# Edge sums over segments of eight tiles, with the one-hot stationary and the messages moving

## The chip, the cores and the metric

The kernel runs on one core of a Trainium2 chip. The metric is the device time of one execution in microseconds. A core has TensorE (PE; its weight loads are listed as PEld), VectorE (DVE), ScalarE (ACT), GpSimd (POOL) and SyncE (SP, here an issuer of DMAs). Each runs its own instructions in order, and they wait for one another at semaphores.

## The reference

Two layers of a graph network over 1250 nodes of 512 features and 21250 edges, which come sorted by their target node `dst`. Layer 0 (relational) is not touched. Layer 1, in short, for `h` the normalised rows of `x`:

```
mish(z) = z * tanh(softplus(z))
edge_feat = concat([h[src], h[dst], edge_attr])        # 21250 x (512 + 512 + 64)
hid       = mish(edge_feat @ W1 + b1)
messages  = mish(hid @ W2 + b2)                        # 21250 x 512
agg       = segment_sum(messages, dst, 1250)           # the edge sums
u         = mish(concat([h, agg]) @ W3 + b3)
y         = h + u @ W4 + b4
out       = x + (y - mean) * rsqrt(var + eps) * gamma + beta
```

## The kernel before, in words

The edges are padded to 168 tiles of 128 edges; four tiles make a group, so there are 42 groups. The stages follow one another with a barrier between them: layer 0, the node products (`node_products`: `h @ W1` by nodes, rows written to HBM), the edge stage (`edge_mlp`), the node MLP (`node_mlp`).

In the edge stage each engine runs a program written out by hand: `step(i, d, j)` for one group `d`, with parts of the groups d-2 to d+3 in it. Steps 3 to 38 are a hardware loop with two steps in its body; the steps ahead of it and behind it are written out. `there(j, x)` says whether group j+x exists. The order on an engine is that of the calls in `step`. A group's way: GpSimd gathers rows into `X` (L1306); TensorE adds edge attributes and node rows in PSUM `pz1` (`edge_products`, L1004 and L1008); VectorE adds these to `X` (`preactivation`, L1183); ScalarE computes mish as sigmoid (L1102), arctangent (L1111) and sine (L1115), and VectorE multiplies (`times`, L1187); TensorE transposes (L1016); ScalarE writes `h_hi` from PSUM (`hi_part`, L1122) and VectorE the remainder `h_lo` (L1192); TensorE makes the hidden products, 12 fp32r matmuls per tile (L1026); VectorE adds the bias (L1200); the same mish on `X2` into `U2` (sigmoid L1107) gives the messages.

The edge sums: since the edges are sorted, the targets of a tile lie within a window of 16 nodes. Per tile VectorE makes a one-hot of 128 edges x 16 nodes (L1207). TensorE multiplies, in plain fp32, four chunks of 128 message features as stationary operand with the one-hot as moving operand (`window_products`, L1033), which gives features x nodes in PSUM `pg`, two buffers. VectorE adds the 128 x 4 x 16 result to `aggt` (features x nodes in SBUF) at a column that it reads into a register (`sum_up`, L1212). An edge product of tile k may start when VectorE has added tile k-2 of its PSUM half to `X` (`z1_at`). A second branch, `general`, serves graphs whose tiles don't fit the windows; it isn't taken with these inputs.

In the node MLP SP loads `w3` (four DMAs, L1487) and, once two chunks of its low parts are made, `w4` (L1490). `x1`, the rows of x, stays in SBUF from layer 0 to the end; GpSimd adds beta to it tile by tile (L1610), between its subtractions for the inputs (L1604).

## Time and profile before

| what | us |
|---|---|
| median of 3 runs (lowest, highest) | 1523.96 (1523.03, 1525.76) |
| the profiled execution | 1523.84 |
| its span | 1522.1 |
| TensorE busy | 1371.9 (90%) |
| VectorE busy | 1008.7 (66%) |
| ScalarE busy | 878.8 (58%) |
| GpSimd busy | 496.3 (33%) |

The edge stage lies roughly between 580 and 1386 us of the span, the node MLP behind 1388. A row of the timeline gives the start, the length and what ran; matmul ends are modelled, so the distance between two starts says more of TensorE's pace than a length does. Tile names stand without numbers: `U` is U1 or U2, `pz` is pz1 or pz2, `X` is X or X2, `w_hi` is w2_hi or another weight's.

### The profile page before, as it was taken

What the parts mean: (1) busy time and instruction counts of PE and PEld (TensorE: products, weight loads), DVE (VectorE), ACT (ScalarE), POOL (GpSimd) and SP (SyncE); (2) the same over time, 40 slices, a digit from 0 to 9 for tenths busy, and PEclk for the clock granted to TensorE, in tenths of its full rate; (3) what the DMA queues carried; (4) which work ended last, traced back from release to release, by engine and by line L of the source; (5) the groups of instructions that cost most, each with busy time, mean ns of one, the idle gap of its engine ahead of it and who ended that gap; (6) DMA issues with size and microseconds to landing.
All of it is one profiled execution on the core that took longest, in us unless ns stands there. A gap on an engine that the chain in (4) does not pass through costs nothing. (4 is left out here: it accounts for less than half of the span.)

```text
span 1522.1 us, 23572 instructions
## 1 busy us (share of the span) xinstructions
PE 1371.9 (90%) x7408; PEld 1148.3 (75%) x7408; DVE 1008.7 (66%) x1851; ACT 878.8 (58%) x777; POOL 496.3 (33%) x517
## 2 busy tenths in 40 slices
PE   4888888999998794899999999999999999995994
PEld 2777776777776572788888888888888888884773
DVE  7777776444444763677777777777777777752346
ACT  8100000333332323788888888888888888883551
POOL 2677775310000005333333333333333333202520
PEclk9999999999999795999999999999999999995997
DMA  5677775222221545333333333323333323203002
GB/s 147 184 206 206 205 219 171 63 79 73 77 77 49 166 127 152 95 88 94 86 88 89 96 93 97 86 86 89 86 93 87 88 86 92 55 1 111 0 1 67
DMA packets 65612, 154.40 MB, mean 101 GB/s; under 512 B 12874, under 2 KB 13426, under 8 KB 65562
## 3 DMA queue, kind: packets, MB, share of 16 engines
q0 software_dynamic: 26880, 88.10, 20.3%
q1 hardware_dynamic: 37586, 64.50, 14.8%
q10 hardware_dynamic: 1096, 1.20, 0.3%
q8 instruction: 23, 0.38, 0.1%
q14 instruction: 27, 0.22, 0.0%
HBM read 140.89 MB, written 12.87 MB: 101 GB/s over the span
## 5 line engine op out<-in xcount | busy, mean ns | idle before, releaser
L1306 POOL DMA_INDIRECT X<-xa_rows,src_idx x168 | 162.1, 965 | 543.0 <-DVE U L1187 424.2
L1026 PE MATMUL pz<-w_hi,h_hi 128*128 128x512 f32 x672 | 272.2, 405 | 0.0
L1026 PE MATMUL pz<-w_hi,h_lo 128*128 128x512 f32 x672 | 263.5, 392 | 0.0
L1026 PE MATMUL pz<-w_lo,h_hi 128*128 128x512 f32 x672 | 262.6, 391 | 0.0
L411 ACT ACTIVATE wb_hi<-coef 128x512 fp32r<-128x512 f32 x64 | 40.5, 633 | 355.2 <-PEq L468 210.2
L292 PE MATMUL l_ps<-S,rows 128*128 128x128 f32 x1344 | 186.3, 286 | 31.1 <-DMA rows<-h_rows,src_idx 15.9
L292 PEld LDWEIGHTS l_ps<-S,rows 128*128 128x128 f32 x1344 | 163.8, 194 | 53.5 <-issue 43.5
L1187 DVE TENSOR_TENSOR U<-U,X 128x2048 f32<-128x2048 f32 x84 | 191.8, 2284 | 6.9 <-ACT U L1115 6.2
L1033 PEld LDWEIGHTS pg<-one,U 128*128 128x128 f32 x1344 | 173.8, 198 | 17.1 <-DVE U L1187 6.5
L286 POOL DMA_INDIRECT rows<-h_rows,src_idx x168 | 163.1, 971 | 58.3 <-PE l_ps L292 32.5
L1033 PE MATMUL pg<-one,U 128*128 128x16 f32 x1344 | 164.8, 260 | 6.3 <-DVE U L1187 6.3
L1115 ACT ACTIVATE U<-U,quarter 128x2048 f32<-128x2048 f32 x84 | 168.4, 2005 | 0.5
L1192 DVE TENSOR_TENSOR h_lo<-pt,h_hi 128x512 fp32r<-128x512 f32 x168 | 115.8, 689 | 77.2 <-ACT h_hi L1122 56.5
L1200 DVE TENSOR_TENSOR X<-pz,b2b 128x512 f32<-128x512 f32 x168 | 115.0, 685 | 76.1 <-PE pz L1026 75.5
L1111 ACT ACTIVATE U<-U 128x2048 f32<-128x2048 f32 x84 | 159.7, 1902 | 0.1
L1122 ACT ACTIVATE h_hi<-pt 128x512 fp32r<-128x512 f32 x168 | 98.7, 587 | 98.8 <-PE pz L1026 52.2
L306 DVE TENSOR_TENSOR G<-G,l_ps 128x512 f32 x168 | 115.4, 687 | 58.4 <-PE l_ps L292 50.9
L1026 PEld LDWEIGHTS pz<-w_hi,h_lo 128*128 128x128 f32 x672 | 126.3, 188 | 29.3
L1026 PEld LDWEIGHTS pz<-w_lo,h_hi 128*128 128x128 f32 x672 | 126.9, 189 | 24.9
L1026 PEld LDWEIGHTS pz<-w_hi,h_hi 128*128 128x128 f32 x672 | 126.7, 189 | 24.9 <-DVE h_lo L1192 0.4
L479 PE MATMUL l_ps<-wb_hi,g_hi 128*125 128x512 f32 x320 | 128.4, 401 | 4.4 <-DVE g_lo L664 3.5
L661 DVE TENSOR_TENSOR wb_lo<-coef,wb_hi 128x512 fp32r<-128x512 f32 x64 | 45.6, 713 | 123.3 <-ACT wb_hi L411 123.3
(165 smaller groups left out, 2349.1 us busy)
## 6 DMA issues: line engine op xcount, KB each, us to landing
coef<-in_bases SPq DMA_DIRECT2D x64, 256.0 KB, 2.6
ea<-in_edge_attr SPq DMA_DIRECT2D x84, 128.0 KB, 2.7
wx<-xb_parts SPq DMA_DIRECT2D x168, 64.0 KB, 1.8
xb_parts<-parts_b SPq DMA_DIRECT2D x10, 448.0 KB
rows<-h_rows,src_idx POOLq DMA_INDIRECT x168, 3.7
dst_b<-in_dst_e SPq DMA_DIRECT2D x42, 64.0 KB, 2.4
X<-xa_rows,src_idx POOLq DMA_INDIRECT x168, 3.7
x<-in_x SPq DMA_DIRECT2D x5, 448.0 KB
```

Of the source, the lines that this page charges most:

```text
L286: eng.indirect_dma_start(rows[:, q, :], None, h0_rows, bass.IndirectOffsetOnAxis(ap=src_idx[:, t:t + 1], axis=0))\
L292: mm = eng.matmul(ps[:, bank, c * NB * WN:(c + 1) * NB * WN], rows[:, q, c * P:(c + 1) * P], S[:, q, :, :].rearrange("p b n -> p (b n)"), ...
L306: return eng.tensor_tensor(window, window, ps[:, bank, :].rearrange("p (m n) -> p m n", n=WN), ALU.add)
L479: mm = eng.matmul(b_ps[0:NP, k, :], a[:, s, cols], w[:, s, :], start=(m == 0 and n == 0), stop=(m == pieces - 1 and n == 2))
L1026: mm = eng.matmul(pz2[:, k % 2, :], part[:, k % 2, c * P:(c + 1) * P], w[:, c, :], start=(n == 0), stop=(n == 3 * KC - 1))
L1033: mm = eng.matmul(pg[:, k % 2, c * WN:(c + 1) * WN], U2[:, s, k * D + c * P:k * D + (c + 1) * P], one[:, s, k, :], start=True, stop=True)
L1111: eng.activation(u[:, d % 2, :], u[:, d % 2, :], ACT.Arctan).then_inc(done, 1)
L1115: eng.activation(u[:, d % 2, :], u[:, d % 2, :], ACT.Sin, bias=quarter[:, :], scale=-2.0)\
L1187: eng.tensor_tensor(u[:, d % 2, :], u[:, d % 2, :], z[:, d % 2, :], ALU.mult)\
L1192: eng.tensor_tensor(h_lo[:, k % 2, :], pt[:, k % 2, :], h_hi[:, k % 2, :].bitcast(F32), ALU.subtract).then_inc(lo_at, 1)
L1200: eng.tensor_tensor(X2[:, d % 2, k * D:(k + 1) * D], pz2[:, k % 2, :], b2b[:, :], ALU.add)\
L1306: eng.indirect_dma_start(X[:, s, k * D:(k + 1) * D], None, xa_rows, bass.IndirectOffsetOnAxis(ap=src_idx[:, t:t + 1], axis=0))\
```

## The change

Eight tiles (two groups) make a segment; there are 21. Segment s owns a window of 128 columns of a wider `aggt` (1328 columns, 32 of them ahead of node 0), beginning at 60 s. Per tile VectorE makes a one-hot of 128 edges x 128 nodes in fp32. TensorE takes the one-hot as stationary operand and the tile's messages, 512 columns in plain fp32, as moving operand, and accumulates the eight tiles of a segment in one PSUM bank (`pg[:, 0]`, nodes x features). ScalarE copies the finished bank to SBUF (`segment_out`), TensorE transposes the copy in four pieces into the other bank (`segment_back`), and VectorE adds these to `aggt` (`segment_add`). The first sum of a segment waits for the copy of the segment before. The check for the general branch is made once more in the node products, for windows of 128.

`U2` now lies in the cells of `x1`. SP writes `x1` to HBM in the node products, reads it back in the node MLP ahead of `w4`, and GpSimd adds beta behind all its subtractions. On VectorE the register loads and the `sum_up` calls go from the step, the one-hots stand behind the second preactivation, and `segment_add` at the end of even steps. In the diff stand, in this order: the placement of x1 and `aggt`, the writes of x1 (SP), the tiles of the edge stage, TensorE, ScalarE, VectorE, and the node MLP on SP and GpSimd.

```diff
-        x1 = sbuf(whole, "x1", [NP, NT, D])
+        x1_cells = sbuf(whole, "x1", [P, NT, D])
+        x1 = x1_cells[0:NP, :, :]
...
-            aggt = sbuf(st, "aggt", [P, KC, NPAD])
+            aggt = sbuf(st, "aggt", [P, KC, AGG])
...
+            for t in range(0, NT, 2):
+                for own in NP_CUTS:
+                    eng.dma_start(x1_v[own, t:t + 2, :], x1[own, t:t + 2, :]).then_inc(pad_out, 16)
...
+    one = sbuf(st, "one", [P, 2, TG, P])
+    SG = sbuf(st, "SG", [P, D])
-    U2 = sbuf(st, "U2", [P, 2, GF])
+    U2 = x1_cells[:, 0:2 * TG, :].rearrange("p (s k) f -> p s (k f)", s=2)
-    one = sbuf(st, "one", [P, 2, TG, WN])
...
-        def window_products(s, k):
+        def sum_products(i, d, k):
+            t = tile(i, d, k)
+            first = grp(0, d) % 2 == 0 and k == 0
+            last = grp(0, d) % 2 == 1 and k == TG - 1
+            eng.wait_ge(one_at, t + 1)
+            if k == 0:
+                eng.wait_ge(msg, grp(i, d) + 1)
+            if first:
+                wait(eng, seg_sb, segment(i, d))
+            eng.matmul(pg[:, 0, :], one[:, d % 2, k, :], U2[:, d % 2, k * D:(k + 1) * D], start=first,
+                       stop=last).then_inc(sum_mm, 1)
+
+        def turn_back(done):
             for c in range(KC):
-                mm = eng.matmul(pg[:, k % 2, c * WN:(c + 1) * WN], U2[:, s, k * D + c * P:k * D + (c + 1) * P],
-                                one[:, s, k, :], start=True, stop=True)
-            return mm
+                mm = eng.transpose(pg[:, 1, c * P:(c + 1) * P], SG[:, c * P:(c + 1) * P], ident[:, :])
+            mm.then_inc(done, 1)
+
+        def segment_back(i, d):
+            eng.wait_ge(seg_sb, segment(i, d) + 1)
+            wait(eng, seg_at, segment(i, d))
+            turn_back(seg_t)
...
             if there(j, 0):
                 hidden_products(i, d, 1)
+            if there(j, -3) and d % 2 == 0:
+                segment_back(i, d - 3)
             if there(j, -2):
                 sum_products(i, d - 2, 0)
...
+        def segment_out(i, d):
+            eng.wait_ge(sum_mm, tile(i, d, TG))
+            wait(eng, seg_t, segment(i, d))
+            eng.activation(SG[:, :], pg[:, 0, :], ACT.Identity).then_inc(seg_sb, 1)
...
         def step(i, d, j):
+            if there(j, -3) and d % 2 == 0:
+                segment_out(i, d - 3)
             if there(j, -2):
                 arc(U2, i, d - 2, sig2, arc2)
...
+        def one_hot(i, d, k):
+            t = tile(i, d, k)
+            wait(eng, sum_mm, tile(i, d - 2, k) + 1)
+            eng.tensor_scalar(one[:, d % 2, k, :], iota_e[:, :], seg_rel[:, bass.ds(t, 1)], None,
+                              ALU.is_equal).then_inc(one_at, 1)
...
+        def segment_add(i, d):
+            eng.wait_ge(seg_t, segment(i, d) + 1)
+            add_columns(bass.ds(segment(i, d) * SEG_STEP, P)).then_inc(seg_at, 1)
...
+            for t in range(0, NT, 2):
+                for own in NP_CUTS:
+                    eng.dma_start(x1[own, t:t + 2, :], x1_v[own, t:t + 2, :]).then_inc(x1_back, 16)
             eng.wait_ge(w_lo_at, 2)
             eng.dma_start(raw[:, 0:KC, :], w4.rearrange("(c p) n -> p c n", p=P)).then_inc(w4_in, 16)
...
-                if t == 0:
-                    eng.wait_ge(rows_in[3], 32)
+            eng.wait_ge(rows_in, 128)
+            eng.wait_ge(x1_back, 16 * NT)
+            for t in range(NT):
                 eng.tensor_tensor(x1[:, t, :], x1[:, t, :], rows[:, 3, :], ALU.add).then_inc(f1, 1)
```

The order on ScalarE, in the second step of the loop's body (an even step). Before, around the start of the step: sigmoid of X, `h_hi` of tile 0, arctangent of U2, `h_hi` of tile 1, sine.

```order
L1102 ACTIVATE U<-X 128x2048
L1120 REGISTER_ALU
L1122 ACTIVATE h_hi<-pt 128x512
L1110 REGISTER_ALU
L1111 ACTIVATE U<-U 128x2048
...
L1122 ACTIVATE h_hi<-pt 128x512
L1115 ACT_TABLE_LOAD
L1115 ACTIVATE U<-U,quarter 128x2048
```

The same place in the changed kernel (`x` is U2 in the cells of x1, `SG` the copy of the segment's sums):

```order
L1177 ACTIVATE U<-X 128x2048
L1200 REGISTER_ALU
L1202 ACTIVATE h_hi<-pt 128x512
L1185 REGISTER_ALU
L1187 ACTIVATE SG<-pg 128x512
L1190 REGISTER_ALU
L1191 ACTIVATE x<-x 128x2048
...
L1202 ACTIVATE h_hi<-pt 128x512
L1195 ACT_TABLE_LOAD
L1195 ACTIVATE x<-x,quarter 128x2048
```

One instruction, L1187, stands between `h_hi` of tile 0 and the arctangent; all others keep their order. On TensorE, in the same step, from the last matmul of a hidden product to the next edge product, before:

```order
L1026 MATMUL pz<-w_hi,h_lo 128x512
L1039 REGISTER_ALU
L1042 REGISTER_ALU
L1033 MATMUL pg<-one,U 128x16 x4
...
L1033 MATMUL pg<-one,U 128x16 x4
L1000 ISA
...
L1004 MATMUL pz<-wc_hi,ea_hl 128x512
```

and in the changed kernel:

```order
L1084 MATMUL pz<-w_hi,h_lo 128x512
L1107 REGISTER_ALU
L1103 MATMUL pg<-ident,SG 128x128 x4
L1093 REGISTER_ALU
L1095 REGISTER_ALU
L1098 MATMUL pg<-x,one 128x512
L1093 REGISTER_ALU
L1098 MATMUL pg<-x,one 128x512
...
L1062 MATMUL pz<-wc_hi,ea_hl 128x512
```

Four transposes of the copy come in ahead of the two tiles' sums, and each tile's four calls are one. On SP, in the node MLP, the changed kernel issues ten reads of x1 (five pairs like the two here) between w3 and w4; before, L1490 follows L1487 directly.

```order
L1562 DMA raw<-in_w 128x2x512 x4
L1566 DMA x<-x_rows 112x2x512
L1566 DMA x<-x_rows 13x2x512
...
L1568 DMA raw<-in_w 128x4x512
L1572 DMA out<-x 112x512
```

The reads wait for nothing, so they enter the queue behind w3 and ahead of w4.

## Rows read from the trace of the kernel before

**Rows 1.** The page: busy us (share of the span) xinstructions of TensorE.

```profile
PE 1371.9 (90%) x7408; PEld 1148.3 (75%) x7408; DVE 1008.7 (66%) x1851; ACT 878.8 (58%) x777; POOL 496.3 (33%) x517
```

**Rows 2.** Stretches: us, sum, busy PE, PEld, DVE, ACT, POOL; PEclk, DMA, GB/s.

```profile
700.00:900.00 200.00, 200.00 (x1146) 172.17 (x1145) 156.24 (x288) 175.46 (x133) 69.47 (x77) 1.00 0.32 90
```

**Rows 3.** Timeline, one step, TensorE: start us, us, engine line op out<-in xcount.

```profile
1003.94 0.39 PE L1026 MATMUL pz<-w_hi,h_lo 128*128 128x512 f32 x1
...
1004.17 0.96 PE L1033 MATMUL pg<-one,U 128*128 128x16 f32 x8
...
1004.97 0.49 PE L1026 MATMUL pz<-w_hi,h_hi 128*128 128x512 f32 x1
...
1005.30 0.40 PE L1026 MATMUL pz<-w_lo,h_hi 128*128 128x512 f32 x1
...
1007.84 0.39 PE L1004 MATMUL pz<-wc_hi,ea_hl 128*128 128x512 f32 x1
...
1009.21 0.60 PE L1016 MATMUL pt<-ident,U 128*128 128x128 f32 x4
...
1009.56 0.48 PE L1026 MATMUL pz<-w_hi,h_hi 128*128 128x512 f32 x1
```

**Rows 4.** The page's costliest groups, plain fp32 products: xcount | busy, mean | idle.

```profile
L292 PE MATMUL l_ps<-S,rows 128*128 128x128 f32 x1344 | 186.3, 286 | 31.1 <-DMA rows<-h_rows,src_idx 15.9
...
L1033 PE MATMUL pg<-one,U 128*128 128x16 f32 x1344 | 164.8, 260 | 6.3 <-DVE U L1187 6.3
```

**Rows 5.** Timeline, the same step, ScalarE and VectorE [idle before <-releaser].

```profile
1001.22 1.91 ACT L1111 ACTIVATE U<-U 128x2048 f32<-128x2048 f32 x1
...
1004.42 0.60 ACT L1122 ACTIVATE h_hi<-pt 128x512 fp32r<-128x512 f32 x1 [1.30 <-PE pz L1026]
...
1005.96 0.69 DVE L1192 TENSOR_TENSOR h_lo<-pt,h_hi 128x512 fp32r<-128x512 f32 x1 [0.34 <-issue]
...
1006.57 1.27 DVE L1183 TENSOR_TENSOR X<-X,pz 128x512 f32<-128x512 f32 x2
...
1009.38 2.28 DVE L1187 TENSOR_TENSOR U<-U,X 128x2048 f32<-128x2048 f32 x1
```

**Rows 6.** Timeline, the node sums of layer 0, TensorE, a stretch without a pause.

```profile
59.80 4.38 PE L292 MATMUL l_ps<-S,rows 128*128 128x128 f32 x36
```

**Rows 7.** Timeline, the end of the edge stage, ScalarE, VectorE and TensorE.

```profile
1356.80 1.91 ACT L1111 ACTIVATE U<-U 128x2048 f32<-128x2048 f32 x1
...
1364.87 1.28 ACT L1107 ACT_TABLE_LOAD   x1 [2.85 <-PE pg L1033]
...
1371.33 2.00 ACT L1115 ACTIVATE U<-U,quarter 128x2048 f32<-128x2048 f32 x1
...
1375.76 2.29 DVE L1187 TENSOR_TENSOR U<-U,X 128x2048 f32<-128x2048 f32 x1 [0.56 <-issue]
...
1378.10 7.01 PE L1033 MATMUL pg<-one,U 128*128 128x16 f32 x32 [3.27 <-DVE U L1187]
```

**Rows 8.** Timeline, the node products ahead of the edge stage, VectorE.

```profile
519.87 0.69 DVE L781 COPY rows_a<-ab_ps 125x512 f32<-125x512 f32 x1 [1.84 <-PE ab_ps L890]
```

**Rows 9.** DMA, 1394 to 1407 us in 40 equal slices: GB/s.

```profile
GB/s 391 384 372 340 353 315 303 290 284 321 347 296 309 284 321 309 321 328 252 284 321 328 384 397 384 391 384 303 170 101 38 0 0 0 0 0 0 0 0 0
```

**Rows 10.** Timeline, the first turns of the node MLP (L1569 and L1654: w4).

```profile
1407.07 1.90 ACT L1569 ACTIVATE w_hi<-raw 128x2048 fp32r<-128x2048 f32 x1
...
1409.01 3.07 DVE L1654 TENSOR_TENSOR w_lo<-raw,w_hi 128x2048 fp32r<-128x2048 f32 x1 [4.72 <-ACT w_hi L1569]
...
1411.99 1.28 DVE L1664 TENSOR_TENSOR Z<-p,rows 125x512 f32<-125x512 f32 x2
...
1414.80 1.06 ACT L1576 ACTIVATE U<-Z 125x1024 f32<-125x1024 f32 x1
...
1419.45 1.22 DVE L1667 TENSOR_TENSOR U<-U,Z 125x1024 f32<-125x1024 f32 x1 [6.18 <-ACT U L1581]
...
1423.31 1.02 PE L1520 MATMUL pt<-ident,U 125*128 125x125 f32 x8
```

More of the change, by code:

```diff
@@ L46 @@
 BR = ED
+SEG = 2 * TG
+SEG_STEP = 60
+SEG_PAD = 32
+AGG = SEG_STEP * (T // SEG - 1) + P
+AGG_WINDOWS = -(-N // P)
 ROWS = 8
@@ L363, in _ @@
             with eng.Else():
-                gathers(eng, w_mm, WINDOWS)
+                gathers(eng, mm_done, WINDOWS)
             eng.wait_ge(bias_in, 32)
@@ L988, in steps, with segment @@
             step(0, j, j)
+    def segment(i, d):
+        return i + d // 2
     def there(j, d):
@@ L1040, in sum_products @@
             t = tile(i, d, k)
-            if not general:
-                eng.wait_ge(one_at, t + 1)
-                eng.wait_ge(sum_at, t + 1)
-                window_products(d % 2, k).then_inc(sum_mm, 1)
-            else:
-                carry()
-                with eng.Fori(0, WINDOWS, 1) as w:
-                    eng.wait_ge(g_one, t * WINDOWS + w + 1)
-                    window_products(d % 2, k).then_inc(g_mm, 1)
+            carry()
+            with eng.Fori(0, AGG_WINDOWS, 1) as w:
+                n = t * AGG_WINDOWS + w
+                eng.wait_ge(one_at, n + 1)
+                eng.matmul(pg[:, 0, :], one_g[:, :], U2[:, d % 2, k * D:(k + 1) * D], start=True,
+                           stop=True).then_inc(sum_mm, 1)
+                eng.wait_ge(seg_sb, n + 1)
+                turn_back(seg_t)
         def plain_step(i, d, j):
@@ L1092, in step @@
                 transposes(i, d + 1, 3)
-        steps(eng, plain_step if general else step, -3, GROUPS + 1)
+        steps(eng, plain_step if general else step, -3, GROUPS + 2)
     def act_program(eng, general):
@@ L1155, in step @@
                 hi_part(i, d + 1, 0)
-        steps(eng, plain_step if general else step, -2, GROUPS + 1)
+        steps(eng, plain_step if general else step, -2, GROUPS + 2)
     def dve_program(eng, general):
-        starts = [eng.alloc_register(f"l1_start{general}{k}") for k in range(TG)]
         eng.memset(quarter[:, :], HALF_PI).then_inc(quarter_at, 1)
@@ L1201, in second_preactivation @@
                 .then_inc(z2_at, 1)
-        def one_hots(i, d):
-            wait(eng, sum_mm, tile(i, d - 1, 0))
-            for k in range(TG):
-                t = tile(i, d, k)
-                eng.tensor_scalar(one[:, d % 2, k, :], iota[:, :], dst_rel[:, bass.ds(t, 1)],
-                                  None, ALU.is_equal).then_inc(one_at, 1)
-        def add_window(k, base):
-            window = aggt[:, :, bass.ds(base, WN)]
-            return eng.tensor_tensor(window, window,
-                                     pg[:, k % 2, 0:KC * WN].rearrange("p (c n) -> p c n", c=KC),
+        def one_hot(i, d, k):
[3 more added lines that the diff above has]
+                              ALU.is_equal).then_inc(one_at, 1)
@@ L1214, in add_window, with add_columns, window_adds @@
+        def add_columns(col):
+            window = aggt[:, :, col]
+            return eng.tensor_tensor(window, window, pg[:, 1, :].rearrange("p (c n) -> p c n", c=KC),
                                      ALU.add)
[L1216 removed]
+        def segment_add(i, d):
+            eng.wait_ge(seg_t, segment(i, d) + 1)
+            add_columns(bass.ds(segment(i, d) * SEG_STEP, P)).then_inc(seg_at, 1)
+        def window_adds(i, d, k):
             t = tile(i, d, k)
[L1218 to L1237 removed]
@@ new lines, in window_adds @@
+            eng.wait_ge(seg_at, t * AGG_WINDOWS + 1)
+            eng.tensor_copy(node[:, :], dst_idx[:, bass.ds(t, 1)]).then_inc(g_node, 1)
+            with eng.Fori(0, AGG_WINDOWS, 1) as w:
+                n = t * AGG_WINDOWS + w
+                eng.wait_ge(g_node, n + t + 1)
+                eng.tensor_scalar(one_g[:, :], iota_e[:, :], node[:, :], None,
+                                  ALU.is_equal).then_inc(one_at, 1)
+                eng.wait_ge(one_at, n + 1)
+                eng.tensor_scalar(node[:, :], node[:, :], -float(P), None, ALU.add)\
+                    .then_inc(g_node, 1)
+                eng.wait_ge(sum_mm, n + 1)
+                eng.tensor_copy(SG[:, :], pg[:, 0, :]).then_inc(seg_sb, 1)
+                eng.wait_ge(seg_t, n + 1)
+                add_columns(bass.ds(SEG_PAD + w * P, P)).then_inc(seg_at, 1)
@@ L1239, in plain_step @@
+            if k == TG - 1:
+                eng.sem_inc(summed, TG)
         def plain_step(i, d, j):
@@ L1249, in plain_step @@
                 for k in range(TG):
-                    sum_up(i, d, k)
+                    window_adds(i, d, k)
         def step(i, d, j):
-            if there(j, -2):
-                eng.reg_load(starts, dst_row[0:1, bass.ds(tile(i, d - 2, 0), TG)])
             if there(j, 0):
@@ L1259, in step @@
                 preactivation(i, d + 2, 1)
+            if there(j, -1):
+                for k in range(TG):
+                    one_hot(i, d - 1, k)
             if there(j, 3):
@@ L1270, in step @@
                 second_preactivation(i, d, 0)
-            if there(j, -2):
-                sum_up(i, d - 2, 0)
             if there(j, 1):
@@ L1283, in step @@
                 lo_part(i, d + 1, 0)
-            if there(j, -1):
-                one_hots(i, d - 1)
             if there(j, 0):
                 second_preactivation(i, d, 3)
-            if there(j, -2):
-                sum_up(i, d - 2, 2)
-                sum_up(i, d - 2, 3)
-        eng.sem_inc(g_at if general else sum_at, 1 if general else 2)
-        steps(eng, plain_step if general else step, -4, GROUPS + 1)
+            if there(j, -3) and d % 2 == 0:
+                segment_add(i, d - 3)
+        if general:
+            eng.sem_inc(seg_at, 1)
+        steps(eng, plain_step if general else step, -4, GROUPS + 2)
     def pool_program(eng, general):
-        carry = carrier(eng, pool_turns)
         xb_rows = xb_parts.rearrange("n h f -> n (h f)")
@@ L1443, in node_mlp @@
     in_lo_at = sem(st, "in_lo_at")
-    rows_in = [sem(st, f"rows5_in{n}") for n in range(4)]
+    rows_in = sem(st, "rows5_in")
     eps_at = sem(st, "eps2_at")
@@ L1655, in _ @@
                               ALU.subtract).then_inc(w_lo_at, 1)
-            for n in range(4):
-                eng.wait_ge(rows_in[n], 32)
+            eng.wait_ge(rows_in, 128)
             for g, tiles in enumerate(turns):
```

158 lines of the change are left out of this document (90 added, 68 removed).

## The prediction

> **What bounds the kernel now.** I read the busy shares first: TensorE is busy 90% of the span [rows 1]. That is an average over stages, so next the table of stretches: from 700 to 900 us, in the middle of the edge stage, TensorE is busy 200.00 of 200.00 us at a granted clock of 1.00 (the level of 2.4 GHz), VectorE 156 us, ScalarE 175 us [rows 2]. In this stage a microsecond of TensorE's work is a microsecond of the time, and ScalarE, with 88%, has little room. Then the timeline of one step, TensorE first. A hidden product is twelve fp32r matmuls of 512 columns that start 0.23 us apart (1003.94, then 1004.17). The edge sums of one tile begin at 1004.17; the next hidden product starts at 1004.97, and its second matmul at 1005.30, 0.33 behind the first where 0.23 is the pace [rows 3]. So one tile's sums cost 0.80 + 0.10 = 0.90 us. The groups of the page say what they are: L1033 stands 1344 times, two instructions for each of 168 x 4 calls, and so does L292, the other product of plain fp32 operands [rows 4]. Last, ScalarE and VectorE in the same step [rows 5]: they run just ahead of TensorE, and the place at which they meet it decides the change.
>
> **The sums on TensorE.** Removed: per tile eight instructions with 16 moving columns, 0.90 us. Added: one call per tile, as plain fp32 two instructions, each with 512 moving columns. No row shows this shape. From below: two at the pace of the fp32r matmuls, 2 x 0.23 = 0.46 us. From above: 36 of the L292 products with 128 columns take 4.38 us, (4.38 - 0.29)/35 = 0.117 us apart [rows 6]; four times as many columns give 2 x 4 x 0.117 = 0.94 us. That spacing could also be the weight load's, since the sums with 16 columns are 0.80/8 = 0.10 us apart, so the upper end is not proved. I take 0.92, near the row of the same operands: 0.117 for 128 columns is twice the fp32r pace of 0.23/4 = 0.058, and 2 x 2 x 0.23 = 0.92. The change of the sums is 168 x (0.92 - 0.90) = +3.4 us; at the lower end it would be 168 x (0.46 - 0.90) = -74 us.
>
> The Trainium skill, page "FP8 and Floating Point Precision", section "TensorE Precision Notes", says that true fp32 makes four passes through the array, one for each pairing of high and low halves. By that rule the lower end is out and the sum keeps its +3.4; the spacing of 0.117 us agrees with two passes per instruction, but it does not exclude one pass under a weight load.
>
> **The turning back.** Added: 21 times four transposes of 128 columns. Those of L1016 take from 1009.21 to 1009.56, 0.35 us [rows 3], and the 0.09 by which the fp32r matmul behind them is late: 0.44 x 21 = 9.2 us. TensorE never pauses in this stretch, so all of it counts.
>
> **The wait on ScalarE.** Removed with nothing gained: VectorE's four window additions per group and its register loads; VectorE has 44 us free of 200 [rows 2], and its wider one-hots (128 columns instead of 16) and one addition per segment fit there. Added, and the main term: ScalarE copies the segment's sums out of PSUM first in every even step, ahead of the arctangent of U2. That copy waits for the last sums of the segment, which TensorE ends late in the step before. In the trace the arctangent runs at 1001.22 and the cast of h_hi at 1004.42, during the very time in which ScalarE now has to wait [rows 5]. By hand: the last sums end 0.92 + 0.16 after 1004.17, at 1005.25 (a matmul's end lies 0.39 - 0.23 = 0.16 behind its slot); ScalarE starts 0.09 later (1004.33 to 1004.42 for h_hi); the copy, like the PSUM read of h_hi, 0.60; the arctangent 1.91; h_hi 0.60; then VectorE's h_lo 0.69 and the first addition to X, half of 1.27 [rows 5]. That adds up to 1009.8, or about 1009.6 with the overlap of about 0.1 us between neighbours on one engine (the second addition of the pair starts before the first has ended). TensorE's next work behind the hidden product is the edge product of tile 2 (L1004 at 1007.84 [rows 3]), which needs this addition's PSUM half free. It is now at 1007.86 and waits 1.75 us (1.5 to 1.95). Queued behind it on TensorE is everything: transposes, the next hidden product, the sums. Even steps that have all of this are those of groups 4, 6, ..., 38: 18 x 1.75 = 31.5 us. Behind h_hi the sine is late too: before, VectorE's product of the messages began 4.96 us after h_hi did (1004.42 to 1009.38); with h_hi at 1007.75 it ends at 1012.7 + 2.28 = 1015.0, against sums that want it at 1014.6 (the hidden product starts at 1009.56 + 0.02 + 1.75, takes 12 x 0.23 + 0.10, the turning back 0.4). Up to 0.5 us more per segment, 9 us; I count 0 and keep it for the range. The copy itself is 0.3 us per group on ScalarE, inside its 25 us free of 200.
>
> **The end of the edge stage.** There, the arctangent of group 40 runs at 1356.80, long before its sigmoid of group 41, which waits 2.85 us for TensorE's sums and loads its table at 1364.87 [rows 7]. Now the copy of group 39's segment stands before that arctangent: copy 0.60, arctangent 1.91, table load 1.28 (as at 1364.87) and sine 2.00 push the sigmoid by 5.8 us. Of this 2.4 is covered, because VectorE began the last product only at 1375.76, 2.4 us after the sine was ready, held by window additions that no longer exist. The last four tiles' sums (7.01 us for 32 instructions at the low clock [rows 7]) keep their length: 0.22 us per instruction before, and now 4 tiles x 4 x 512 columns at 1.2 GHz, 6.8 us. Then come a last copy, transposes (0.44 at twice the length) and addition, 0.6 + 0.9 + 0.7, in place of one short window addition: +2.0. Together 3.4 + 2.0 = +5.4, say 5.6 with the waits between.
>
> **x1 out and in.** Messages now lie where x1 lay, so x1 is written to HBM before the stage (2.56 MB) and read back after it. The writes are ten more issues on SP in a stretch where VectorE waits 1.84 us for TensorE in a tile [rows 8]; the few small segment operations on VectorE sit in that same wait. Cost 0; without the cover about 2 us. The reads stand on SP ahead of w4. From 1394 on the queues move about 325 GB/s [rows 9], so 2.56 MB takes 7.9 us. The queues fall silent near 1404, with w4 in, but ScalarE casts it (L1569) only at 1407.07 [rows 10], so 3.0 is slack: the cast comes 4.9 later, at 1412.0, ends 1.90 later, w4_lo takes 3.07 to 1417.0, the two additions for Z 1.28 to 1418.3. From the sigmoid at 1414.80 to the end of the product at 1420.67 were 5.87 us; now that is 1424.2, where TensorE wanted the product at 1423.31: 0.9, and some half a microsecond for what w4 holds up on ScalarE beside it. Cost 1.5 us (0 to 8). GpSimd's additions to x1, now behind all its subtractions, are needed only at the end and cost 0.
>
> **Sum.** 3.4 + 9.2 + 31.5 + 5.6 + 1.5 = 51.2 us. The profiled execution took 1523.84 us (span 1522.1), 0.12 under the median of 1523.96: 1523.84 + 51.2 = **1575 us**.
>
> **Rivals.** (a) ScalarE catches up: it idles 1.30 us before h_hi [rows 5], and more in each step, and if that room carries the copy, TensorE never waits. For it: 25 us free of 200. Against it: the wait has a fixed place, before the idle time and not in it. Time 1523.84 + 3.4 + 9.2 + 5.6 + 1.5 = 1544. (b) The other side, faster: the fp32 instruction streams its 512 columns in one pass, so a tile's sums cost 0.46. Place: all 168 tiles; price -74 in place of +3.4: 1523.84 + 51.2 - 77.4 = 1498, or more, up to about 1515, where ScalarE's 88% and the gathers hold the step. It decides as soon as a tile costs under 0.90 - 47.8/168 = 0.62 us. For it: no row excludes it. Against it: the spacing of L292, exactly double the fp32r pace. (c) The delay goes round: VectorE's product of the hidden rows comes late, GpSimd's gathers start later, and the odd steps wait as well, besides the 9 us of late messages: another 10 to 25 us, 1585 to 1600. For it: GpSimd waits on that very product. Against it: the odd steps have no copy, and ScalarE regains its idle time there. (d) The segments don't fit and the branch for general graphs runs. A segment of 1024 edges spans 1024 x 1250/21250 = 60.2 nodes, the step is 60 and there are 32 nodes of margin before the segment, so this hardly can be; with ten windows per tile it would add milliseconds.
>
> **Numbers.** Forecast 70%, by itself 1560 to 1590; (a) 12%; (b) 6%; (c) 11%; (d) 1%. The range 1545 to 1597 takes in half of (a) and most of (c), and an upper sum of 0.94 per tile (+3.4). A measurement can tell about 0.2%, 3 us, from no change. Only (b) is faster: 0.06; same 0.02, out of the lower end of (a), if the end stages cost less than counted; the rest, 0.92, is slower.
>
> **What would show it.** In the middle of the stage TensorE should no longer be busy 200 of 200: about 1.75 us idle in every second step, before the L1062 edge product, released by VectorE's addition to X; ScalarE's copy should wait 4 us for TensorE. The new sums should stand 336 times at about 0.46 us between starts. The two steps of a segment should take 8 x 0.02 + 0.44 + 1.75 = 2.35 us more than two steps now. If TensorE stays full and the time is near 1544, the wait was the wrong step; if the fp32 instructions start 0.23 us apart, the price of the sums was.

## The result and the profile after

The changed kernel takes 1583.23 us (median; 1582.22 to 1584.73), the kernel before 1523.49 in the same comparison: a ratio of 1.0392, 95% interval 1.0374 to 1.0410, or 59.7 us more. The forecast was 1575, in a range from 1545 to 1597.

The page of the changed kernel, busy time of the engines, to be held against [rows 1]:

```profile
PE 1394.7 (88%) x6485; PEld 1067.1 (67%) x6485; DVE 1007.4 (64%) x1714; ACT 888.8 (56%) x798; POOL 496.5 (31%) x519
```

TensorE has 923 matmuls fewer and is busy 23 us longer. The middle of the edge stage, in the columns of [rows 2]:

```profile
700.00:900.00 200.00, 192.49 (x848) 142.43 (x847) 144.96 (x239) 167.07 (x130) 63.88 (x71) 1.00 0.29 83
```

TensorE was busy 200.00 of 200 us; now 7.5 us are missing, and VectorE and ScalarE are busy for less of the time than before as well. No engine is full, so the engines wait for one another. The waits from 750 to 1350 us (engine, line, waited for: us in total, times, longest) show where:

```profile
ACT SG L1187 <- PE pg L1098: 63.7, 16, 4.0
PEld pz L1062 <- DVE X L1264: 30.9, 16, 1.9
PE pz L1062 <- DVE X L1264: 23.9, 16, 1.5
...
PEld pg L1098 <- DVE x L1268: 2.0, 8, 0.4
```

ScalarE's copy (L1187) waits 4.0 us for the sums, once in each of 16 segments, and as often TensorE's edge product (L1062) waits for VectorE's addition to X. One of these places on the timelines, ScalarE, VectorE, TensorE:

```profile
1029.76 0.60 ACT L1187 ACTIVATE SG<-pg 128x512 f32<-128x512 f32 x1 [3.98 <-PE pg L1098]
1030.25 1.91 ACT L1191 ACTIVATE x<-x 128x2048 f32<-128x2048 f32 x1
1032.06 0.58 ACT L1202 ACTIVATE h_hi<-pt 128x512 fp32r<-128x512 f32 x1
...
1032.68 0.69 DVE L1273 TENSOR_TENSOR h_lo<-pt,h_hi 128x512 fp32r<-128x512 f32 x1 [3.08 <-ACT h_hi L1202]
1033.28 1.28 DVE L1264 TENSOR_TENSOR X<-X,pz 128x512 f32<-128x512 f32 x2
...
1032.13 0.40 PE L1084 MATMUL pz<-w_hi,h_lo 128*128 128x512 f32 x1
1034.02 0.50 PE L1062 MATMUL pz<-wc_hi,ea_hl 128*128 128x512 f32 x1 [1.49 <-DVE X L1264]
```

It is the chain of [rows 5] with the copy ahead of it: copy, arctangent, h_hi, h_lo, addition, each waiting for the one before. TensorE starts 1.89 us behind its last matmul where 0.23 is the pace: 1.66 us lost.

### The profile page after: what moved, and what is told of

Read it like the earlier page. It is cut to its first block and busy times, and to the rows that moved or that the text cites. A ratio compares the mean times of both kernels' runs of the same rounds, so it can differ in the third digit from the quotient of the medians.

```text
span 1583.0 us, 21295 instructions
## 1 busy us (share of the span) xinstructions
PE 1394.7 (88%) x6485; PEld 1067.1 (67%) x6485; DVE 1007.4 (64%) x1714; ACT 888.8 (56%) x798; POOL 496.5 (31%) x519
## 3 DMA queue, kind: packets, MB, share of 16 engines
q0 software_dynamic: 26880, 88.10, 19.4%
## 5 line engine op out<-in xcount | busy, mean ns | idle before, releaser
L1084 PE MATMUL pz<-w_hi,h_hi 128*128 128x512 f32 x672 | 287.5, 428 | 0.0
L1084 PE MATMUL pz<-w_hi,h_lo 128*128 128x512 f32 x672 | 267.1, 397 | 0.0
L1084 PE MATMUL pz<-w_lo,h_hi 128*128 128x512 f32 x672 | 266.0, 396 | 0.0
L1098 PE MATMUL pg<-x,one 128*128 128x512 f32 x336 | 171.4, 615 | 10.5 <-issue 7.9
L1062 PE MATMUL pz<-wc_hi,ea_hl 128*128 128x512 f32 x168 | 93.2, 555 | 52.2 <-DVE X L1264 37.0
L486 PE MATMUL l_ps<-wb_hi,g_lo 128*125 128x512 f32 x320 | 127.1, 397 | 0.0
L1264 DVE TENSOR_TENSOR X<-X,pz 128x512 f32<-128x512 f32 x168 | 111.0, 683 | 24.7 <-DMA X<-xa_rows,src_idx 17.1
L486 PE MATMUL l_ps<-wb_lo,g_hi 128*125 128x512 f32 x320 | 126.5, 395 | 0.0
```

The source lines that it names most:

```text
L486: mm = eng.matmul(b_ps[0:NP, k, :], a[:, s, cols], w[:, s, :], start=(m == 0 and n == 0), stop=(m == pieces - 1 and n == 2))
L1062: eng.matmul(pz1[:, k % 2, :], ea_hl[:, s, k * P:(k + 1) * P], wc_hi[:, :], start=True, stop=False)
L1084: mm = eng.matmul(pz2[:, k % 2, :], part[:, k % 2, c * P:(c + 1) * P], w[:, c, :], start=(n == 0), stop=(n == 3 * KC - 1))
L1098: eng.matmul(pg[:, 0, :], one[:, d % 2, k, :], U2[:, d % 2, k * D:(k + 1) * D], start=first, stop=last).then_inc(sum_mm, 1)
L1264: eng.tensor_tensor(own, own, pz1[:, k % 2, :], ALU.add).then_inc(z1_at, 1)
```

## The experiments

Each kernel was timed beside the kernel before (1523.7 to 1524.1). "Two steps" is the time of one segment in the steady part, from the starts of one instruction between 700 and 1300 us: in the changed kernel (1263.3 - 718.2)/14 = 38.94 us by the row of its copy (line, engine, operation, count: ns; first and last start):

```profile
L1187 ACT ACTIVATE SG<-pg x15: 598/598/598, 718.2 to 1263.3; 128x512 f32<-128x512 f32 x15
```

For the kernel before, VectorE's products serve, two a step and 4.1 us apart, so that 32 steps take 1288.0 - 4.1 - 700.7 = 583.2 us and two steps 36.45:

```profile
L1187 DVE TENSOR_TENSOR U<-U,X x66: 2281/2283/2287, 700.7 to 1288.0; 128x2048 f32<-128x2048 f32 x66
```

**1. The copy later.** ScalarE's row in a step:

```
-            if there(j, -3) and d % 2 == 0:
-                segment_out(i, d - 3)
             if there(j, -2):
                 arc(U2, i, d - 2, sig2, arc2)
             if there(j, 0):
                 hi_part(i, d, 1)
+            if there(j, -3) and d % 2 == 0:
+                segment_out(i, d - 3)
```

> One edit: ScalarE takes a segment's sums out of PSUM behind the rounding of tile 1 in the even steps and no longer ahead of the arctangent. Theory (the wait's place): the arctangent starts as in an odd step, VectorE's first addition to X is no longer late, and the stall of about 1.7 us in each second step before TensorE's edge product of tile 2 goes. Two steps, 38.9 us in the changed kernel, become 36.9 to 37.3, and the time about 1583 - 19 x 1.7 = 1551 (1546 to 1557). Rival A (the stall is not the copy's, but VectorE's, whose one-hots now stand behind the two additions): the stall stays and the time is 1579 to 1584. Rival B (the later copy holds up the next segment's first sum on TensorE): half of the stall comes back as a wait at the sums, 1562 to 1570.

Measured: 1544.13, ratio 1.0131 (1.0112 to 1.0151). The copy's row gives two steps of (1270.6 - 714.4)/15 = 37.08 us:

```profile
L1187 ACT ACTIVATE SG<-pg x16: 600/600/600, 714.4 to 1270.6; 128x512 f32<-128x512 f32 x16
```

From 700 to 900 us TensorE is full again:

```profile
700.00:900.00 200.00, 200.00 (x885) 149.52 (x884) 151.58 (x239) 174.91 (x136) 69.30 (x77) 1.00 0.31 90
```

The place of the wait is settled, and rivals A and B fall. The gain, 39.1 us, is above the 32 that were expected: two steps fall by 1.86, over some 18 segments 33.5 us; the rest lies at the end, where the last two copies stand 18.6 us apart instead of 22.1. Of these 3.5 us, 1.7 are the clock's: the last eight instructions of sums take 3.67 us at a granted clock of 1.00, where they took 5.37 at a mean of 0.68 in the changed kernel.

**2. No turning back.** Copy, transposes and addition dropped, and the wait of a segment's first sum for the copy:

```
-            if first:
-                wait(eng, seg_sb, segment(i, d))
...
-                segment_back(i, d - 3)
...
-                segment_out(i, d - 3)
...
-                segment_add(i, d - 3)
```

> The copy out of PSUM, the four transposes and the addition to the sums are left out (so the summed messages stay zero in the output); the sums themselves stay as in the changed kernel. If the wait and the turning back are as reckoned, the time falls by the stall (about 31), by 20 x 0.44 = 9 for the transposes and by about 2.5 at the end of the edge stage: 1583 - 42 = 1541 (1536 to 1546), some 9 to 11 below the kernel whose copy stands later. Rival: TensorE has the transposes for nothing (they lie in a wait that comes anyway), and the two kernels are within 4 us. For the pace of the hidden products (0.234 us from one to the next where it was 0.230): if the fp32 products of 512 columns set it, it stays at 0.234 here; if the transposes or the copy do, it goes back to 0.230.

Measured: 1531.52, ratio 1.0043 (1.0027 to 1.0059), 12.6 below the later copy, and two steps of 36.66. Turning back thus costs 37.08 - 36.66 = 0.42 us a segment where TensorE is full, and 0.44 was reckoned for its transposes; the rest of the 12.6 lies at the end of the stage. The hidden products stay 0.234 apart, so neither transposes nor copy set that pace.

**3. The kernel before, with x1 out and back.** Only the residual's way (the writes to HBM, not shown, are those of the changed kernel):

```
+    U2 = x1_cells[:, 0:2 * TG, :].rearrange("p (s k) f -> p s (k f)", s=2)
...
+                    eng.dma_start(x1[own, t:t + 2, :], x1_v[own, t:t + 2, :]).then_inc(x1_back, 16)
             eng.wait_ge(w_lo_at, 2)
             eng.dma_start(raw[:, 0:KC, :], w4.rearrange(...)).then_inc(w4_in, 16)
```

> The kernel before, with one part of the change alone: the residual's rows are written to HBM during the node products and read back ahead of w4, and the messages of the second activation stand in their cells; the sums stay 16 columns at a time. Theory: the edge stage is as before (two steps 36.3 us, hidden products 0.230 us apart), and the stages behind it are longer by the late w4 as in the changed kernel, 8 us: 1523.5 + 8 = 1531 (1528 to 1533). Rival A (the place of the messages slows the reading of TensorE's operands): hidden products 0.234 us apart, 42 x 56 x 0.004 = 9 us more, 1540. Rival B (reading the rows back is hidden, and the changed kernel's longer tail has another cause): 1523 to 1525.

Measured: 1533.60, ratio 1.0060 (1.0047 to 1.0074), 9.6 us more: the theory's side, a little above it. Hidden products are 0.228 to 0.229 apart, so the place of the messages is not what slows them. But the nearness to 8 is in part luck. From the first load of w3 (1385.38) to the end (1531.8) are 146.4 us, 12.8 more than before, while that load comes 3.1 us earlier than before. GpSimd's first addition to x1 still stands between its subtractions here. It waits for the reads, and TensorE waits for the subtraction behind it, which the changed kernel avoids by its other order on GpSimd:

```profile
1410.73 1.26 POOL L1622 TENSOR_TENSOR x<-x,rows 125x512 f32<-125x512 f32 x1 [17.82 <-DMA x<-x_rows]
...
1414.28 0.79 PE L1520 MATMUL p<-w_hi,in_hi 128*125 128x512 f32 x1 [10.95 <-POOL in_lo L1615]
```

In the changed kernel the tail reads so (SyncE's queue, then ScalarE's cast of w4):

```profile
1441.27 2.93 SPq L1562 DMA_DIRECT2D raw<-in_w  x4
1444.24 8.02 SPq L1566 DMA_DIRECT2D x<-x_rows  x10
1452.30 0.40 SPq L1568 DMA_DIRECT2D raw<-in_w  x1
...
1468.60 1.92 ACT L1647 ACTIVATE w_hi<-raw 128x2048 fp32r<-128x2048 f32 x1 [7.71 <-DMA raw<-in_w]
```

From the table of transfers, the changed kernel's line for w4 (KB, median us from issue to landing):

```profile
raw<-in_w SPq DMA_DIRECT2D x1, 1024.0 KB, 16.3
```

In the kernel before that line ends in 6.1. The cast begins 27.3 us after the first load of w3; it was 18.6 (1407.07 in [rows 10], the load at 1388.48). From that load to the end are 141.7 us for 133.6.

**4. 32 bytes higher.** One unused buffer ahead of X:

```
+    sbuf(st, "pad_32", [P, 8])
     X = sbuf(st, "X", [P, 2, GF])
```

> The changed kernel with the buffers of the edge stage from X on moved up by 32 bytes, so that the left operands of the hidden products (h_hi, h_lo) start at a multiple of 64 plus 32 bytes as they did in the kernel before (in the changed kernel: at a multiple of 64). Theory (placement): the hidden products are 0.230 us apart again instead of 0.234, and the time falls by about 42 x 56 x 0.004 = 9 us to 1574 (1572 to 1577). Rival (the pace follows from what stands between the hidden products, the fp32 sums of 512 columns instead of those of 16): 0.234 us apart, and the time is that of the changed kernel, 1581 to 1585.

Measured: 1580.34, ratio 1.0362 (1.0347 to 1.0378). On TensorE's timeline seven steps from matmul to matmul take 1.61 us, 0.230 each, against 0.234 in the changed kernel:

```profile
1012.23 0.39 PE L1085 MATMUL pz<-w_lo,h_hi 128*128 128x512 f32 x1
...
1013.84 0.39 PE L1085 MATMUL pz<-w_hi,h_lo 128*128 128x512 f32 x1
```

So the pace does hang on the place, and still only 2.9 us came back: two steps are 38.74. While the copy holds up ScalarE the loop's length is not TensorE's, and the messages, which TensorE waited for 8 times in 600 us, make it wait 30 times (6.9 us).

**5. Three edits at once:** 1, 4 and the ten reads of x1 behind w4's load:

```
-            for t in range(0, NT, 2):
-                for own in NP_CUTS:
-                    eng.dma_start(x1[own, t:t + 2, :], x1_v[own, t:t + 2, :]).then_inc(x1_back, 16)
             eng.wait_ge(w_lo_at, 2)
             eng.dma_start(raw[:, 0:KC, :], w4.rearrange(...)).then_inc(w4_in, 16)
+            for t in range(0, NT, 2):
+                for own in NP_CUTS:
+                    eng.dma_start(x1[own, t:t + 2, :], x1_v[own, t:t + 2, :]).then_inc(x1_back, 16)
```

> Three edits at once on the changed kernel: the copy behind the rounding of tile 1 (1544.1 by itself), the edge stage's buffers from X on 32 bytes higher (hidden products 0.2295 us apart and not 0.2335), and the residual's rows read back behind w4 in SP's queue and not ahead of it. Theory (the three add up): with the copy out of the way TensorE sets the pace again, so that 42 x 56 x 0.004 = 9 us come back, of which the shift alone gave only 3 while the stall stood; w4 lands 6 to 8 us after its issue and not 17, and the stages behind the edges take 134 to 136 us from the first load of w3 to the end instead of 141.7: 1544 - 9 - 7 = 1528 (1524 to 1532). Rival A (the shift's gain is taken by the messages, which then are late): 1535 to 1539. Rival B (the longer tail is the reading itself, wherever it stands): the tail stays at 140 or more and the time is 1533 to 1537.

Measured: 1533.15, ratio 1.0054 (1.0037 to 1.0071). The tail did as the theory said, 135.6 us (w3's first load at 1397.14, span 1532.7). The pace too is 0.230, but two steps gained only 37.08 - 36.75 = 0.33 of the 0.45 expected, and the last two copies stand 20.0 us apart where they stood 18.6. These 1.4 us are the clock's again: the last eight instructions of sums take 5.10 us at a mean granted clock of 0.72, for 3.67 at 1.00. Of the 9 us from the pace about 5 are there. The three add up in kind, not in full.

**6. Left and right operand alike.** The later copy, with w2's parts moved to a multiple of 64:

```
+                sbuf(edge_st, "pad_w2", [P, 8])
                 w2_hi = sbuf(edge_st, "w2_hi", [P, KC, D], F32R)
...
+    sbuf(st, "pad_32", [P, 8])
     X = sbuf(st, "X", [P, 2, GF])
```

The first line moves all behind it by 32 bytes, the second X, h_hi, h_lo and what lies between by 32 more, so that h stands at a multiple of 64 as in experiment 1.

> The kernel with the later copy, and w2's parts (the right operands of the hidden products) moved so that they start at a multiple of 64 bytes, as h_hi and h_lo do in it; so far the right ones stood at a multiple of 64 plus 32 in every kernel. Theory A (what counts is where the left operand stands): hidden products 0.2335 us apart and 1544 (1541 to 1547). Theory B (what counts is that left and right operand stand alike within 64 bytes): 0.2295 us apart and 1535 (1532 to 1538). Neither: a pace of its own, above 0.235 or below 0.229.

Measured: 1539.82 (1533.71 to 1542.49), ratio 1.0094 (1.0067 to 1.0122), and 2.30 us for ten steps, 0.230 each:

```profile
1010.23 0.39 PE L1086 MATMUL pz<-w_lo,h_hi 128*128 128x512 f32 x1
...
1012.53 0.39 PE L1086 MATMUL pz<-w_hi,h_lo 128*128 128x512 f32 x1
```

The pace is theory B's, the time between the two; two steps are 36.78 for 37.08. h stands at a multiple of 64, as it did at 0.234; of the hidden products' operands only w2 has moved within 64 bytes.

**7. The same from the other side.** The kernel before, h_hi and h_lo with all behind them 32 bytes higher, nothing else:

```
+    sbuf(st, "pad_32", [P, 8])
     h_hi = sbuf(st, "h_hi", [P, 2, D], F32R)
```

> The kernel before, with nothing changed but the place of h_hi, h_lo and the buffers behind them, 32 bytes higher: the left operands of the hidden products then start at a multiple of 64 bytes while w2's parts start at a multiple of 64 plus 32, as they do in the changed kernel. Theory (unlike places within 64 bytes slow the fp32r products): 0.2335 us apart and not 0.230, two steps 36.3 + 0.4 = 36.7 us, and 1523.5 + 20 x 0.4 = 1531 (1528 to 1534). Rival (the pace hangs on the sums' form, or on where w2 and h lie as a whole): 0.230 us apart and 1522 to 1525.

Measured: 1531.00, ratio 1.0047 (1.0031 to 1.0062), and on the timeline ten steps of 2.34 us, 0.234 each, where [rows 3] have 2.54 us for eleven, 0.231:

```profile
1011.41 0.40 PE L1027 MATMUL pz<-w_lo,h_hi 128*128 128x512 f32 x1
...
1013.75 0.40 PE L1027 MATMUL pz<-w_hi,h_lo 128*128 128x512 f32 x1
```

The placing alone costs 6.9 us in a stage that TensorE bounds; two steps are 36.77 for 36.45.

**8. One pass.** The three edits of 5, and the messages written as fp32r by VectorE's product into a buffer of their own; `one` is fp32r too, and SG moves into cells of x1:

```
-            eng.matmul(pg[:, 0, :], one[:, d % 2, k, :], U2[:, d % 2, k * D:(k + 1) * D], ...
+            eng.matmul(pg[:, 0, :], one[:, d % 2, k, :], messages[:, d % 2, k * D:(k + 1) * D], ...
```

> The three edits of the mended kernel, and the messages rounded to fp32r before they are summed, so that a tile's sum is one fp32r product of 512 columns (the lower part of each message is left out of the sums). If the price of a fp32 product is its four passes, a tile's sum takes 0.23 to 0.24 us in place of 0.86, TensorE has 168 x 0.62 = 104 us less, and ScalarE, busy 88 of 100 us in the kernel with the later copy, becomes the bound: a step of 16.0 to 16.8 us instead of 18.2, and 1528 - 42 x 1.6 = 1460 (1445 to 1480). Rival (fp32r of 512 columns behind a one-hot takes two passes too): 0.43 us per tile, TensorE's step 16.5, and about the same time of 1460 to 1475; the starts of the sums tell the two apart.

Measured: 1521.29, ratio 0.9981 (0.9970 to 0.9991), far from 1460. The sums do take one pass: two of them take 1028.68 - 1028.10 = 0.58 us, for 1.72 in fp32:

```profile
1028.10 0.74 PE L1100 MATMUL pg<-messages,one 128*128 128x512 f32 x2 [0.35 <-DVE messages L1271]
1028.68 0.39 PE L1064 MATMUL pz<-wc_hi,ea_hl 128*128 128x512 f32 x1
```

But TensorE's free time became a wait (waits from 750 to 1350 us):

```profile
DVE X L1266 <- DMA X<-xa_rows,src_idx: 45.6, 32, 3.5
...
PEld pz L1064 <- DVE X L1266: 41.3, 32, 3.2
```

In each step VectorE waits for the gathered rows, and TensorE then for VectorE. The gathers are released by VectorE's product of the hidden rows; that circle is 18.2 us long (two steps 36.46), as long as TensorE's work was. I had reckoned with ScalarE as the next bound; the gathers come first.

**9. Waits tile by tile.** Experiment 8, and four semaphores for each buffer of X in place of one (GpSimd waits by them too, ahead of each gather):

```
-            if k == 0 and not general:
-                eng.wait_ge(a_in[d % 2], count(i, d, 64))
+            if not general:
+                eng.wait_ge(a_in[d % 2][k], count(i, d, 16))
```

> The kernel with rounded messages (one fp32r product per tile; the lower part of each message is left out), and one more edit: the gathered rows of X are waited for tile by tile, with a semaphore for each of the four tiles, where VectorE's first addition waited for all four. In the kernel without it VectorE waited for the gathers once in each step (45.6 us in 600, 32 times, up to 3.5) and TensorE's edge products then for VectorE. Theory (that wait is the loop's bound now): tile 0 is there 3.8 us before tile 3 (gathers 1.27 us apart), the wait goes, TensorE's 1.2 us a step before the edge products goes too, and the time falls by 42 x 1.0 to 1.25 = 42 to 52 us, 1469 to 1480; ScalarE, busy 89 of 100 us at a step of 18.0 us, allows down to 16.0. Rival A (ScalarE's round of sigmoid, arctangent and sine is as long as the step anyway): 1505 to 1521. Rival B (the gathers themselves are late, tile 0's too): a few us only, 1510 to 1521.

Measured: 1471.11, ratio 0.9643 (0.9624 to 0.9663), as the theory has it. The wait for the gathers is gone from the table, two steps take 33.97, and the stretch shows the engine that is near its limit now, ScalarE with 189 of 200:

```profile
700.00:900.00 200.00, 192.08 (x924) 152.96 (x923) 163.46 (x268) 189.00 (x148) 75.55 (x84) 1.00 0.35 98
```

It is the fastest kernel here, at the price of messages that are rounded to fp32r.

**10. The same waits with fp32 sums.** Experiment 5 with the edit of 9, in the same lines:

```
+            if not general:
+                eng.wait_ge(a_in[d % 2][k], count(i, d, 16))
```

> The mended kernel (fp32 sums kept) with one more edit, the waits for the gathered rows tile by tile, which in the kernel with rounded messages took 50 us off. Theory (two limits lie one behind the other: TensorE's own work first, and the gathers only once the sums are short): TensorE is busy 100 of 100 us in the middle of the edge stage with the fp32 sums, so that the waits are worth nothing there: 1533 (1530 to 1535). Rival (the gathers hold the step in both): two steps fall from 36.7 us towards 34, and the time to 1480 to 1520.

Measured: 1523.06, ratio 0.9997 (0.9987 to 1.0006). Neither: two steps are 36.63 for 36.75, so in the steady part the waits are worth next to nothing, as the theory says; but the stage's first steps are shorter. From its first edge product to the first copy are 670.37 - 581.59 = 88.8 us, where the mended kernel takes 679.70 - 583.28 = 96.4. With the fp32 sums kept, four small edits bring the segment form back to the time of the kernel before and no further.

**11 and 12. Messages in two parts.** GpSimd splits each message into an fp32r part and the rest; two fp32r products a tile, one step later:

```
+                eng.tensor_copy(msg_hi[:, k, :], own).then_inc(hi_cast, 1)
+                eng.wait_ge(hi_cast, t + 1)
+                eng.tensor_tensor(msg_lo[:, k, :], own, msg_hi[:, k, :].bitcast(F32), ALU.subtract)\
+                    .then_inc(split_at, 1)
```

> The three edits of the mended kernel, and the messages split by GpSimd into an fp32r part and the rest (a cast and a subtraction per tile, 0.6 and 1.2 us by the rounding of the attributes' 128x512 and by its subtraction on 64x512, 7.2 us a step beside 7.6 of its own): a tile's sum is two fp32r products of 512 columns, and the sums, copies and one-hots stand one step later. Theory: 0.46 us per tile for 0.86, TensorE's step 18.2 - 4 x 0.4 = 16.6 us, above ScalarE's 16.0; one step's remainder more at the end of the edge stage, about 8 us: 1528 - 42 x 1.6 + 8 = 1469 (1458 to 1485). Rival A (GpSimd's work slows VectorE's, or its gathers come later than they are wanted): a step of 17.2 to 18 us, 1495 to 1528. Rival B (the parts come later than TensorE wants them, in each step): no gain, 1528 or more.

Measured: 1692.81, ratio 1.1115 (1.1096 to 1.1133): the sign of rival A's cause, and far beyond the time given for it. VectorE's small operations beside GpSimd's split:

```profile
999.67 2.52 DVE L1293 TENSOR_SCALAR one<-iota_e,seg_rel 128x128 fp32r<-128x128 f32 x4
1002.23 3.32 DVE L1258 TENSOR_SCALAR ea_n<-dst_b,win_node 32x128 fp32r<-32x128 int32 x4
...
1000.22 1.34 POOL L1430 TENSOR_TENSOR msg_lo<-x,msg_hi 128x512 fp32r<-128x512 f32 x1
1001.51 0.61 POOL L1428 CAST msg_hi<-x 128x512 fp32r<-128x512 f32 x1
1002.19 1.30 POOL L1430 TENSOR_TENSOR msg_lo<-x,msg_hi 128x512 fp32r<-128x512 f32 x1
```

Four one-hots take 2.52 us; in the changed kernel four take 0.87. Not all of the loss need be this: from 700 to 900 us TensorE is busy 167.57 of 200 us and its granted clock is 0.92, where the kernels so far have 1.00; the two were not told apart. Then the same operations in another place, with the waits of 9:

```
-            if there(j, -2):
-                for k in range(TG):
-                    one_hot(i, d - 2, k)
...
                 second_preactivation(i, d, 1)
+            if there(j, -2):
+                for k in range(TG):
+                    one_hot(i, d - 2, k)
```

> The kernel with messages split by GpSimd, and two edits: the waits for the gathers tile by tile, and VectorE's one-hots and window rows moved to where it waited for TensorE (ahead of the second layer's additions of tiles 2 and 3), away from GpSimd's split, beside which the one-hots took 0.705 us each for 0.281 and the window rows 0.724 for 0.273. Theory (the two engines hinder each other in just these operations, and their place in VectorE's row made everything behind them late): they go back to about 0.28 us, and the step to TensorE's 16.7 to 17.3 us: 1533 - 42 x (18.3 - 17.0) + 8 at the end = 1486 (1472 to 1505). Rival A (the split slows VectorE wherever its small operations stand): 0.5 us or more each, and 1520 to 1600. Rival B (GpSimd's own row, 15.5 us with gathers, left sides and split, makes the gathers late): DMA waits of X at 2 us or more a step, 1540 to 1680.

Measured: 1582.45, ratio 1.0379 (1.0361 to 1.0398), far above the theory's 1486, at a granted clock of 0.94 in the same stretch. The one-hots are back at 0.304 us, the window rows only at 0.600, and now GpSimd is held up, and VectorE's large product with it:

```profile
1016.98 3.28 DVE L1274 TENSOR_TENSOR x<-x,X 128x2048 f32<-128x2048 f32 x1
...
1016.82 1.29 POOL L1430 TENSOR_TENSOR msg_lo<-x,msg_hi 128x512 fp32r<-128x512 f32 x1
1018.06 2.67 POOL L1428 CAST msg_hi<-x 128x512 fp32r<-128x512 f32 x1
```

The product begins 0.16 us behind a subtraction of GpSimd that takes 1.29; it takes 3.28 us, where it takes 2.28 by itself. The cast of 0.6 us behind that subtraction takes 2.67 and ends about 0.5 us behind the product. In these rows the one engine's operation is longer by about what the other still had to run, so that moving the one-hots only chose who is late; ScalarE waits for the split 59.4 us in 600. The Trainium skill, page "SBUF — State Buffer", section "SBUF: two separate sides", says that VectorE and GpSimd share a pair of ports, which the operation that starts first holds to its end, for instance one of VectorE with two SBUF inputs, as this product has, against one of GpSimd that reads SBUF. The rows agree (2.67 us for 0.6, 3.28 for 2.28).

## Why it came out so, step by step

In the steady part two steps grew by 38.94 - 36.45 = 2.49 us, for which the prediction had 2.35. That total is near, its parts less so:

| two steps, us | predicted | measured | from |
|---|---|---|---|
| wait behind the copy | 1.75 | 1.86 | experiment 1 |
| turning back | 0.44 | 0.42 | experiment 2 |
| sums | +0.16 | -0.11 | what remains |
| place of the operands | not foreseen | 0.32 | experiment 7: 36.77 against 36.45 |

- **The wait** was right in its place, its chain and its size, and it is the largest part: 39.1 us with what lies at the end of the stage, 33.5 in the steady part, for 31.5. That it does not go round (rival c) was right: odd steps show no wait, and messages that come late cost 2.0 us in 600.
- **The sums**, step one, were mis-sized by 0.03 to 0.06 us a tile. They stand 336 times, as forecast, and the upper bound's reading (four passes) held, but at the full clock two tiles take 1020.66 - 1018.71 - 0.23 = 1.72 us, 0.86 each, for 0.92. An instruction of 128 columns took 0.117, a quarter of one with 512 takes 0.43/4 = 0.108: four times the shorter row was too much.

```profile
1018.71 1.88 PE L1098 MATMUL pg<-x,one 128*128 128x512 f32 x4
1020.03 0.80 PE L1062 MATMUL pz<-wc_hi,ea_hl 128*128 128x512 f32 x1
1020.66 0.39 PE L1066 MATMUL pz<-wx,ea_n 96*128 96x512 f32 x1
```

- By the rule cited with this step (the Trainium skill, "FP8 and Floating Point Precision", "TensorE Precision Notes") the sum was to keep its four passes; 0.86 us for 512 columns, against 0.23 in fp32r, agrees.
- **The turning back** was right in the steady part. At the end of the stage it adds 3.0 us: from VectorE's last product of messages to the next stage experiment 2 takes 1386.96 - 1379.23 = 7.7 us, the later copy 1399.56 - 1388.85 = 10.7.
- **The end of the edge stage**, forecast at 3.4 + 2.0, was half right. From the last h_hi to VectorE's last product of messages the kernel before takes 1375.76 - 1356.32 = 19.4 us ([rows 7] and the first line here), the changed one 1428.58 - 1405.82 = 22.8: +3.3, as reckoned; with the later copy 1.8 of it goes. From that product to the next stage both take 12.7 us (1388.48 - 1375.76 and 1441.27 - 1428.58), so the +2.0 is not there. The last sums take 5.37 us, for 7.01 before and the 6.8 that the forecast took from the low clock. Before, the granted clock was 0.50 (the level of 1.2 GHz) all through them; now it is 0.68 in the mean, partly at 2.4 GHz, with TensorE idle for 1.98 us ahead of them and at sums for 6.55 us before that. These 1.6 us pay for the last copy, transposes and addition.

```profile
1356.32 0.58 ACT L1122 ACTIVATE h_hi<-pt 128x512 fp32r<-128x512 f32 x1
...
1405.82 0.57 ACT L1202 ACTIVATE h_hi<-pt 128x512 fp32r<-128x512 f32 x1
...
1428.58 2.29 DVE L1268 TENSOR_TENSOR x<-x,X 128x2048 f32<-128x2048 f32 x1 [5.59 <-ACT x L1195]
...
1431.02 5.37 PE L1098 MATMUL pg<-x,one 128*128 128x512 f32 x8 [1.98 <-DVE x L1268]
```

- **x1 back** is the step that failed in size: 1.5 us was forecast, 8.1 came. The step took the reads at 325 GB/s and let w4 follow 4.9 us late, of which 1.5 would reach the end. In fact w4's issue slips from 9.9 to 11.0 us after the first load, and then it lands in 16.3 us for 6.1, beside reads that are still moving, with the queues at 225 to 259 GB/s from 1453 to 1464 us; the cast is 8.7 late, and nearly all of that reaches the end. Put behind w4, the same reads leave a tail of 135.6 us (experiment 5), 2.0 above the kernel before.
- **Not in the prediction at all**: the buffers' new addresses, 6.9 us. The forecast was too low for the place (6.9), x1 (6.6) and the wait in the steady part (2.0), and too high for the sums (some 5) and the end of the stage (2.0). That the total came within 8.2 us is in part luck: these errors cancel in part.

The shares don't add up exactly: 39.1 + 12.6 + 6.9 + 8.1 = 66.7 against 59.7. Of the 7.0 too many, the sums give about 2 (18 x 0.11). Most of the rest is the end of the stage: with nothing to turn back, the way from VectorE's last product to the next stage is 7.7 us in experiment 2, and so 5.0 shorter than in the kernel before, which has its window additions and its long last sums there. The 9.6 us of experiment 3 are not the 8.1 of the changed kernel: there the tail is 12.8 longer, with GpSimd's old order, and what lies ahead of it 3.1 shorter, for which no cause was tried.

## What to carry to other kernels

An operation that waits for an engine's newest result should not stand first in another engine's row: behind one short operation the same copy left TensorE busy 200.00 of 200 us. When work is taken from the engine that bounds a stage, find the next circle before counting the gain; here the gathers' was just as long, and a wait split by tile opened it. A read that is needed late belongs behind the load that is needed early, in the same queue.

## What the runs showed of the hardware

The hidden products, fp32r of 512 columns, start 0.230 us apart where the left and the right operand's buffers stand alike within 64 bytes by the order and the sizes of the buffers (both at a multiple of 64 in experiment 6; both 32 above one in the kernel before and in experiment 4), and 0.234 where the left one stands at a multiple of 64 and the right one 32 above (the changed kernel, experiments 1, 2 and 7). Experiments 4, 6 and 7 change nothing but addresses against the kernels they are held against. The fourth combination and the cause in the chip were not tried, and the 0.228 to 0.229 of experiment 3, where both stand 32 above, have a cause of their own that was not tried. A plain fp32 product appears as two instructions of 0.43 us for 512 columns. VectorE and GpSimd hinder each other in operations from SBUF to SBUF: a one-hot took 0.705 us for 0.28 (experiment 11), a cast of GpSimd 2.67 for 0.61 (experiment 12).
